# Extra TensorE products beside a walk, and another order of the second norm's steps

**Profile.** One profiled execution on the slowest core, in us unless ns is written; L12 is line 12 of the kernel. 1 busy time (PEld: TensorE's weight loads), 2 busy tenths in 40 slices (PEclk: granted clock), 3 DMA queues, 4 the chain that ended last, 5 costly groups with the idle time before them and its releaser, 6 DMA issues.

```text
span 251.6 us, 5292 instructions
## 1 busy us (share of the span) xinstructions
PE 160.9 (64%) x1239; PEld 106.2 (42%) x1240; DVE 178.5 (71%) x940; ACT 135.8 (54%) x335; POOL 98.1 (39%) x164
## 2 busy tenths in 40 slices
PE   1495007999800001465744999668799999999990
PEld 0241003343300000364321333257799999987640
DVE  2854499999994682588779985279388888883056
ACT  4535003999100402348996769448388888882031
POOL 8700004000000002401187787887286766677020
PEclk9999655999975555555559799999799999999998
DMA  6102589913403000000112441251423232110635
GB/s 186 46 1 84 88 95 341 333 49 56 90 3 72 28 0 0 4 3 0 43 53 84 159 140 53 81 142 48 137 73 94 76 93 76 34 42 26 196 142 167
DMA packets 34355, 21.62 MB, mean 86 GB/s; under 512 B 15055, under 2 KB 30377, under 8 KB 34325
## 3 DMA queue, kind: packets, MB, share of 16 engines
q1 hardware_dynamic: 31078, 15.71, 24.5%
q0 software_dynamic: 2272, 4.24, 5.1%
q10 hardware_dynamic: 975, 1.33, 1.5%
HBM read 12.10 MB, written 8.57 MB: 82 GB/s over the span
## 4 chain that ended last, share of the span: by engine, by line
PE 35%; DVE 31%; POOL 11%; issue 8%; DMA 6%; ACT 6%; DVEq 1%; SPq 1%; ACTq 0%
POOL sorted_dram L763 10%; PE bank L1152 7%; PE bank L1153 6%; PE bank L1154 6%; DVE arena_b L1366 6%; DVE arena_c L1357 5%; DVE arena_f L1361 4%; DVE arena_c L1358 3%; PE bank L1108 2%; DVE arena_f L1368 2%; PE bank L1049 2%; PE bank L1051 2%; ACT x_sb L911 2%; PE bank L1085 2%; PE bank L1289 1%
## 5 line engine op out<-in xcount | busy, mean ns | idle before, releaser
L802 POOL DMA_INDIRECT expert_dram<-arena_d,arena_f x39 | 40.2, 1031 | 19.8 <-PE bank L1215 10.3
L985 ACT ACTIVATE arena_f<-bank,up_bias 128x256 f32<-128x256 f32 (+1 forms) x92 | 33.1, 447 | 2.7 <-PE bank L1154 1.3
L1152 PE MATMUL bank<-arena_a,up_hi 128*128 128x256 f16 (+2 forms) x108 | 30.6, 289 | 3.2 <-ACT x L900 2.2
L1154 PE MATMUL bank<-arena_a,up_lo 128*128 128x256 f16 (+2 forms) x108 | 30.5, 288 | 0.0
L1153 PE MATMUL bank<-arena_a,up_hi 128*128 128x256 f16 (+2 forms) x108 | 30.3, 286 | 0.0
L1152 PE MATMUL bank<-down_hi,arena_d 128*128 x156 | 29.4, 224 | 0.7 <-DVE arena_g L1678 0.6
L1678 DVE TENSOR_TENSOR arena_g<-arena_f,arena_d 128x512 f16<-128x512 f32 (+1 forms) x46 | 28.3, 615 | 1.6
L1154 PE MATMUL bank<-down_hi,arena_g 128*128 x156 | 28.8, 224 | 0.0
L1153 PE MATMUL bank<-down_lo,arena_d 128*128 x156 | 28.8, 224 | 0.0
L742 POOL COPY met_at<-arena_b 32x3 f16 (+1 forms) x26 | 4.0, 181 | 60.0 <-DVE arena_b L1426 55.5
L1085 PE MATMUL bank<-arena_b,minus_one 128*128 (+1 forms) x26 | 3.9, 184 | 35.2 <-issue 35.2
(11 more groups left out here) (291 smaller groups left out, 437.7 us busy)
## 6 DMA issues: line engine op xcount, KB each, us to landing
arena_f<-sorted_dram SPq DMA_DIRECT2D x16, 130.0 KB, 2.2
arena_d<-in_L_ffn_up_w SPq DMA_DIRECT2D x6, 256.0 KB, 5.6
arena_d<-in_L_ffn_down_w SPq DMA_DIRECT2D x5, 256.0 KB, 5.7
sorted_dram<-padding SPq DMA_DIRECT2D x9, 130.0 KB, 2.6
x_sb<-in_x SPq DMA_DIRECT2D x4, 256.0 KB, 4.5
arena_c<-row_and_place SPq DMA_DIRECT2D x4, 256.0 KB, 2.8
arena_b<-expert_dram SPq DMA_DIRECT2D x4, 256.0 KB, 4.7
arena_c<-expert_dram ACTq DMA_DIRECT2D x4, 256.0 KB, 5.7
```

The costliest lines, as they stand in the source:

```text
L802: pool.indirect_dma_start(out=expert_dram.ap(), in_=y_row[:, j % Y_SLOTS, n, :], in_offset=None, out_offset=bass.IndirectOffsetOnAxis(ap=p ...
L985: last = act.activation(hid[:, k, m, cols], banks[UP_BANK + HALVES * k + m][:, cols], ACT.Gelu, bias=bias, scale=1.0 / WSCALE)
L1152: pe.matmul(o, a_hi, b_hi, start=start, stop=False)
L1154: return pe.matmul(o, a_lo, b_hi, start=False, stop=stop)
```

**Starting point.**

| what | value |
|---|---|
| median of 3 runs | 252.22 us (252.14 to 252.54) |
| the profiled execution's own time | 253.38 us |
| its span in the profile | 251.6 us |
| PE busy | 160.9 us (64%) |
| DVE busy | 178.5 us (71%) |
| ACT busy | 135.8 us (54%) |
| POOL busy | 98.1 us (39%) |

**Reference program.**

```python
# x = x + align(ctx, layernorm(x)); per batch:
D = sqrt(max(aa + bb - 2 * ctx @ xn.T, 0))        # 77 x 512
R = dtw_cost(D)                                   # R[i,j] = D[i,j] + min of three neighbours
i_idx, j_idx, valid = backtrack(R)                # from the last corner to the first
expanded = zeros(512, 128).at[j_idx].add(ctx[i_idx] * valid)
# x = x + ffn(layernorm(x)); H = 128, I = 512, 8 experts, 2 per token:
scores = sigmoid(xf @ gate_w + bias)
top_scores, top_idx = top_k(scores, 2)            # divided by their sum
eo = gelu(xf @ up_w[e] + up_b[e]) @ down_w[e] + down_b[e]
out = 0.1 * (shared_expert(xf) + sum of weighted eo)
out = out / (max(abs(out), -1) + 1e-6)            # per token
```

**Patch.** TensorE gets products of 512 columns into bank 6, which nothing reads: one in each walk step from the seventh on, three behind the walk, four behind the bounds, one ahead of and four behind the first batch's transposes. The wait for all halves of the weights now also stands ahead of the walk. On VectorE the mask of batch 2 moves behind the first batch's statistics; the choice and placing of batch 0 come ahead of the reciprocals of batch 2 and the statistics of batch 3; the reciprocals of batch 3 come behind the logits of batch 1. On ScalarE the first sigmoid stands ahead of the cast of batch 0's rows, the square roots of batches 2 and 3 stand later, and the cast of batch 1's rows comes behind the second sigmoid.

```diff
--- before.py
+++ after.py
@@ -428,6 +428,7 @@
         SPARE_BANK = 4
         LAST_BANK = 5
         COLUMNS_BANK = 5
+        FILL_BANK = 6
         TERM_BANKS = 7, 4
         BOUNDS_BANK = 7
 
@@ -516,7 +517,7 @@
         def total(t):
             return banks[LAST_BANK][:, t % TPB * H:(t % TPB + 1) * H] if t >= TILES - TPB // HALVES else summed(t)
 
-        def walk(engine, b, meet):
+        def walk(engine, b, meet, beside=None):
 
 
             at, kept, word = [slice(0, 1)], 0, slice(0, 1)
@@ -526,6 +527,8 @@
                 column = bits & (2 * S - 2)
                 word = bass.ds(column, 1)
                 at.append(bass.ds(column, 1))
+                if beside and n >= LAG // 2:
+                    beside(1)
                 if n >= LAG:
                     if n == LAG:
                         engine.wait_ge(part_exits_ready, PER - 1)
@@ -929,20 +932,19 @@
             normalise(0)
             deviation(1)
             turned_high(0)
+            squash(0)
             high_rows(0)
+            normalise(1)
             deviation(2)
-            squash(0)
-            normalise(1)
-            deviation(3)
             turned_high(1)
             normalise(2)
+            deviation(3)
             normalise(3)
             turned_high(2)
             turned_high(3)
-            high_rows(1)
             squash(1)
-            high_rows(2)
-            high_rows(3)
+            for g in range(1, B):
+                high_rows(g)
             for b in range(B):
                 keep_sum(b)
 
@@ -1081,14 +1083,19 @@
                 pe.matmul(banks[b][:], ident[:], x_sb[:, batch_tiles(b), :].rearrange("p n d -> p (n d)"),
                           start=True, stop=False)
 
+            def fill(n):
+                for _ in range(n):
+                    pe.matmul(banks[FILL_BANK][:], minus_one[:], up_hi[:, 0:I], start=True, stop=True)
+
             def meet(q, column):
                 return pe.matmul(banks[WALK_BANK][:, q * PER:(q + 1) * PER], minus_one[:], exits[:, :, column],
                                  start=True, stop=True)
 
             pe.wait_ge(terms_ready, TERMS)
             pe.wait_ge(whole_exits_ready, 1)
-            walk(pe, B - 1, meet).then_inc(walked_by_pe, 1)
-
+            pe.wait_ge(halves_lo, 2 * (E + 1))
+            walk(pe, B - 1, meet, fill).then_inc(walked_by_pe, 1)
+            fill(3)
             pe.wait_ge(met_ready, 1)
             pe.wait_ge(walk_const_ready, 1)
             for end in range(2):
@@ -1098,6 +1105,8 @@
                     mm = pe.matmul(o, own_row[:, 0, first:first + SMALL], met_batch[:, k, :], start=k == 0,
                                    stop=k == PER - 1)
             mm.then_inc(bounds_in_psum, 1)
+            fill(4)
+
             def add_rows(g):
                 if g == ACT_PATH:
                     pe.wait_ge(path_by_act, PATH_STEPS)
@@ -1137,7 +1146,9 @@
             for g in range(B):
                 add_rows(g)
             pe.wait_ge(weights_ready, 1)
+            fill(1)
             turn_batch(0)
+            fill(4)
             ask_gate(0)
             turn_batch(1)
             count_rows(0)
@@ -1469,6 +1480,9 @@
                 for t in group_list(g)[2:]:
                     ins = dve.bn_stats(stats[:, t, :], summed(t))
                 ins.then_inc(stats2_ready, 1)
+                collect(g)
+
+            def collect(g):
                 dve.wait_ge(stats2_ready, g + 1)
                 for t in group_list(g):
                     ins = dve.bn_aggr(mv[:, t, :], stats[:, t, :])
@@ -1560,25 +1574,30 @@
             trace(0)
             hold(1)
             trace(1)
-            hold(2)
-            trace(2)
             first_stats(0)
             rest_stats(0)
+            hold(2)
+            spread(0)
+            trace(2)
             first_stats(1)
-            spread(0)
             rest_stats(1)
             first_stats(2)
             spread(1)
-            rest_stats(2)
             turned_low(0)
+            for t in group_list(2)[2:]:
+                ins = dve.bn_stats(stats[:, t, :], summed(t))
+            ins.then_inc(stats2_ready, 1)
+            keep_logits(0).then_inc(logits_ready, 1)
+            collect(2)
+            choose(0)
+            place_rows(0)
             spread(2)
             first_stats(3)
-            keep_logits(0).then_inc(logits_ready, 1)
             rest_stats(3)
-            choose(0)
-            place_rows(0)
+            turned_low(1)
+            keep_logits(1)
             spread(3)
-            for g in range(1, B):
+            for g in range(2, B):
                 turned_low(g)
                 ins = keep_logits(g)
             ins.then_inc(logits_ready, 1)
```

**Forecast.** The prediction took the second norm's chain up to the last slots to set the end; +0.5 - 0.3 + 1.5 + 0.5 = +2.2 us, less a little for a warm clock, gave 254.2 us, range 251.9 to 256.0.

**After the run.** The kernel now needs 1.4% more time.

The changed kernel takes 256.06 us (median of 4 runs, 255.09 to 256.83) against 252.18 us of the kernel before on the same chip: 3.88 us slower, ratio 1.0145 with a 95% interval of 1.0108 to 1.0183. The profiled execution took 256.83 us, its span is 255.1 us.

A forecast was written before the change was run, and what follows sets the result against it.

The forecast's parts named there:

- the last slots set the end: GpSimd's 24 later scatters start when the last slots are written, after 0.78 us of idling; everything behind shifts with them.
- products +0.5: Nineteen extra TensorE products in the walk cost issue time; a higher clock gives back about 0.6 us; 0.5 us net.
- batch 2's normalising -0.3: Batch 2's reciprocal waits for the whole placing of batch 0, so its normalising gains at most 0.3 us.
- a gap before batch 3's +1.5: Batch 3's normalising waits for transposes 0.4, gate products 0.58, eviction 0.19 and reciprocal pair 0.36: 1.5 us.
- one more cast +0.5: Behind the last sigmoid, one more cast of 0.56 us ahead of the sums that release shared products and count.
- the first batch's logits and choice 1.5 us forward: The new order brings the first batch's logits and choice about 1.5 us forward.
- The clock rose and did not last: TensorE's clock, granted 0.50 (1.2 GHz) during the masks' products, was expected to rise, but perhaps not to last.
- The way to the other side: Clock stays high to the shared products, saving 1.3 us there, about 1 at walk's end and masks: 251.6 us; faster 0.18.

**Why the prediction had the direction right and the size too small.**

**The cause.** The changed kernel takes 256.06 us instead of 252.18 because the slots of batches 1 to 3 come 4.27 us later, and GpSimd's 24 later scatters with them. Moments in the traces are reckoned from T0, the start of the last scan of the walk's tables, which lies ahead of all that the new order moves. The forecast was 254.2 us, range 251.9 to 256.0: the rise was 3.88 us instead of 2.0, and the time lies 0.06 us above the range. Two moves on VectorE make nearly all of it. Choice and placing of batch 0 stand ahead of the reciprocals and statistics of batches 2 and 3: this late order alone, with ScalarE's order that goes with it, put the last slots 2.22 us later (254.49 us against 251.84 on the same chip). Batch 2's mask stands behind the first batch's statistics: added to the extra products, it put them another 1.77 us later. The products alone put them 0.32 us later, and the kernel took 250.73 us against 251.84, a ratio of 0.9972 (0.9933 to 1.0011). The three steps, products, mask and late order, follow one another as 0.32, 1.77 and 2.18 us (44.90 less 42.72), and sum to 4.27. With the late order first, then the mask, then the products, the mask costs 1.40 and the products 0.65.

**That the last slots set the end** held. Before, GpSimd idled 0.78 us for them; after, 2.79. The first later scatter came 4.05 us later, the time rose by 3.88.

**The mask is the main step that failed.** The prediction summed four terms: products +0.5, batch 2's normalising -0.3, a gap before batch 3's +1.5, one more cast +0.5. It left the mask's place out, giving it no term. TensorE adds the masks of all four batches in order, and the first batch's transposes stand behind the last adds. After, the second 24 adds waited 1.72 us for the mask; the rows of the first batch were turned 1.99 us later (22.66 against 20.67 after T0), and with the mask moved on the products alone 1.77 of that (22.74 against 20.97). The move was to bring the first statistics forward; on top of the products it brought them 0.41 us, and it held up the engine that those statistics feed.

**Batch 2's normalising was to gain up to 0.3 us; it lost 3.0** (30.19 against 27.19 after T0). The prediction saw that its reciprocal waits for the placing of batch 0, but took the first batch's logits and choice 1.5 us forward, without working it out; the first sigmoid came 1.18 us later, by the mask and the products. Of the 3.0 us the products make 0.31, the mask 1.76 and the late order 0.93, each added to the one before. With the late order alone batch 2's normalising lost 0.96 us: the square root was done at 120.30 us and the reciprocal started at 121.59, when the placing had ended. The choice did begin 1.30 us earlier there (22.97 against 24.27 after T0), but one of its instructions took 1.07 us instead of 0.19, beside an operation of GpSimd that before met another step. So the first slots stood only 0.38 us earlier, which bought nothing, as GpSimd waits for the last ones. Without these 0.88 us the normalising would have been about where it was, an estimate from these rows; no run took them out.

**The gap before batch 3's normalising was forecast as 1.5 us and measured 1.37** (128.32 less 125.44 and 1.51). This step held, and with it the direction: the gap is there with the late order alone, too (1.38 us). The reciprocal that the forecast had done at 123.25 us starts there, which changes nothing in the sum. The place of the reciprocals is 0.75 us of it: with them put ahead of batch 1's logits, the gap was 0.62 us and the last slots came 0.45 us earlier. The rest is the square root, which now stands behind batch 2's normalising in ScalarE's order, and the reciprocals; batch 3's statistics, now behind the placing, end at 126.62 us, the square root starts at 126.82.

**The cast behind the second sigmoid was forecast at 0.5 us.** With the cast of batch 1 put back ahead of the sigmoid, the sums came 0.40 us earlier, but the last slots only 0.20. The count also waits for the choice on VectorE, which had ended at 42.71 us after T0, 0.06 us ahead of the count (42.77; 42.94 in the changed kernel).

**The products were sized at +0.5 us; alone they cost 0.32 at the slots, added to the new order 0.65.** Alone they make the bounds 0.61 us later, and the higher clock gives half of it back: the 48 adds took 3.48 us instead of 5.30, at a granted clock of 0.76 where it had been 0.50. The clock rose and did not last, as expected: in the changed kernel it was 0.50 again between 124 and 137 us. That the products shorten the time behind the slots is not shown: the kernel with them alone measured 250.73 us against 251.84, which the interval does not tell apart.

**The way to the other side**, a clock that stays high to the shared products, did not come about. After, the first six of these products began at 135.67 us, 0.43 us each, the low clock, and TensorE had been idle for 2.73 us before them. The forecast for this case does not add up either: savings of 1.3 and about 1 us take 254.2 to 251.9 us, not to 251.6.

**What to carry to other kernels.**

Before an operation is moved forward on an engine, look at what it pushes back there, and at who stands behind that in another engine's order: here a mask that came later held up 24 products, and the transposes behind them, which were wanted first, waited too. An earlier first result is worth nothing where the consumer's next block waits for the last one. Products that only raise the clock must be read from the rows they are meant to shorten: here, alone, they cost 0.61 us at the bounds and had given back half when the first batch's rows were turned.

**What the runs showed of the hardware.**

The same products raised the clock at different moments. Five of the kernels hold the same nineteen products in the same walk. Between 1.75 and 11.75 us after T0 the granted clock was 0.67 in the changed kernel and in that with products and mask, and 0.50 with the products alone and in the two kernels that take one step of the late order out of the changed one. In the kernel before, the stretch of the 48 adds kept TensorE busy for 5.41 of 5.50 us and left it at 0.50. The Trainium skill, "TensorE: Matmul & The Clock Gate", Part 1, says that the start of the high clock varies from run to run of one kernel. The traces agree as far as they go, with 0.67 and 0.50 over the same walk, but no kernel here was traced twice.

A short operation of VectorE took over five times as long beside one of GpSimd. In the changed kernel the same instruction over 128x32 took 1.07 us and then 0.19; GpSimd's subtraction of the low halves ran from 120.83 to 121.99 (VectorE's timeline, then GpSimd's):

```profile
120.97 1.07 DVE L1540 SCALAR_TENSOR_TENSOR pick<-met,is_top 128x32 f32<-128x32 f32 x1
...
123.00 0.19 DVE L1540 SCALAR_TENSOR_TENSOR pick<-met,is_top 128x32 f32<-128x32 f32 x1
```

```profile
120.83 1.16 POOL L755 TENSOR_TENSOR row_and_place<-x_sb,row_and_place 128x512 f16<-128x512 f32 x1 [8.45 <-ACT row_and_place L924]
```

In the new order the first sigmoid comes just ahead of the cast that GpSimd waits for, so the subtraction meets the first choice, which takes 0.88 us longer (1.07 less 0.19). The same instruction took 1.07 us in all five kernels with the late order, and 0.19 in the three without it. There the subtraction met the operation behind batch 2's reciprocal instead, which took 0.69 to 0.83 us where the other batches' took 0.16; in the kernel before (VectorE, then GpSimd):

```profile
117.33 0.83 DVE L1482 SCALAR_TENSOR_TENSOR shift<-mv,rstd 128x4 f32<-128x4 f32 x1
```

```profile
116.98 1.16 POOL L752 TENSOR_TENSOR row_and_place<-x_sb,row_and_place 128x512 f16<-128x512 f32 x1 [5.39 <-ACT row_and_place L921]
```

So the change moved this cost from one step to another. The Trainium skill, "SBUF — State Buffer", section "SBUF: two separate sides", says that a VectorE operation with two SBUF inputs and a GpSimd operation that reads SBUF share a pair of ports as a lock, held for the whole instruction. The trace agrees: the slowed instruction has two such inputs and ends at 122.04, just behind GpSimd's 121.99.
